# Biases and residual of a quantized feed-forward layer summed in PSUM by products with diagonal matrices

**Trace summary.** One profiled execution on the slowest core, in us unless ns is written; L12 is line 12 of the kernel. 1 busy time (PEld: TensorE's weight loads), 2 busy tenths in 40 slices (PEclk: granted clock), 3 DMA queues, 4 the chain that ended last, 5 costly groups with the idle time before them and its releaser, 6 DMA issues. The chain is left out here.

```text
span 881.6 us, 14285 instructions
## 1 busy us (share of the span) xinstructions
PE 659.0 (75%) x4054; PEld 534.1 (61%) x4055; DVE 547.5 (62%) x1448; ACT 339.3 (38%) x880; POOL 266.0 (30%) x443
## 2 busy tenths in 40 slices
PE   3824980256565435899999985269999999999992
PEld 3722540113232223678888874169999999999992
DVE  4568899799999945677888755723333333333331
ACT  5475982077777742566666661000000000000000
POOL 5400230133233101122222201324444444444431
PEclk9999996556666657899999997579999999999997
DMA  8213110300000001000000004946666666665643
GB/s 295 63 35 116 29 24 0 126 0 1 1 0 1 1 0 49 1 19 26 25 26 25 25 31 150 309 167 170 187 183 180 182 178 178 179 178 178 179 124 109
DMA packets 47354, 82.72 MB, mean 94 GB/s; under 512 B 10739, under 2 KB 34091, under 8 KB 46987
## 3 DMA queue, kind: packets, MB, share of 16 engines
q1 hardware_dynamic: 38627, 69.86, 24.7%
q0 software_dynamic: 7488, 10.23, 5.7%
q10 hardware_dynamic: 1184, 1.98, 0.7%
HBM read 69.45 MB, written 13.01 MB: 94 GB/s over the span
## 5 line engine op out<-in xcount | busy, mean ns | idle before, releaser
L1796 PEld LDWEIGHTS banks<-arena,early 128*128 128x128 f32 x1248 | 146.9, 194 | 3.6 <-issue 1.7
L1796 PE MATMUL banks<-arena,early 128*128 128x128 f32 x1248 | 147.4, 277 | 1.1 <-ACT arena L1770 1.1
L1807 PE MATMUL banks<-late,arena 128*128 x624 | 141.0, 379 | 0.0
L1770 ACT ACTIVATE arena<-banks 128x256 f32<-128x256 f32 x39 | 14.9, 383 | 289.1 <-PE banks L1786 289.1
L1807 PEld LDWEIGHTS banks<-late,arena 128*128 128x128 f32 x624 | 115.6, 190 | 14.1
L1829 DVE TENSOR_TENSOR arena<-banks,arena 128x1024 f32<-128x1024 f32 x39 | 47.8, 1224 | 112.9 <-PE banks L1796 112.9
L1758 POOL DMA_INDIRECT sum_dram<-arena x39 | 63.7, 1632 | 29.2 <-POOL arena L1756 28.4
L1202 ACT ACTIVATE arena<-banks,arena 128x77 f32<-128x77 f32 x192 | 58.9, 328 | 1.8 <-DVE arena L1382 1.8
L1837 DVE TENSOR_TENSOR arena<-banks,keep 128x256 f32<-128x256 f32 x39 | 16.6, 424 | 68.6 <-PE banks L1807 68.6
L1274 PE MATMUL banks<-late,arena 128*128 128x384 f32 x128 | 51.7, 552 | 7.4 <-ACT arena L1188 5.1
L916 PE MATMUL banks<-keep,arena 128*128 128x128 bf16 x128 | 16.1, 304 | 45.9 <-ACT arena L872 45.9
(11 more groups left out here) (279 smaller groups left out, 1359.0 us busy)
## 6 DMA issues: line engine op xcount, KB each, us to landing
early<-in_L_ffn_W_dram SPq DMA_DIRECT2D x39, 1024.0 KB, 5.1
late<-in_L_ffn_W_dram SPq DMA_DIRECT2D x8, 1024.0 KB, 12.3
sum_dram<-keep SPq DMA_DIRECT2D x17, 128.0 KB, 1.7
keep<-in_x_dram SPq DMA_DIRECT2D x4, 512.0 KB, 9.5
arena<-in_L_ffn_w_dram SPq DMA_DIRECT2D x2, 1024.0 KB, 11.7
y_dram<-keep SPq DMA_DIRECT2D x16, 128.0 KB, 1.7
out_dram<-sum_dram SPq DMA_DIRECT2D x4, 512.0 KB, 5.5
early<-early SPq DMA_DIRECT2D x35, 38.0 KB
```

What stands on the lines that cost most here:

```text
L1796: mm = pe.matmul(h_ps[p][:, j, :], w1[p][:, k, j * P:(j + 1) * P], xT[p][:, k * P:(k + 1) * P], start=(k == 0), stop=(k == KD - 1))
L1807: mm = pe.matmul(y_ps[p], hT[p][:, k * P:(k + 1) * P], w2[:, bass.ds(of[2], 1), k, :].rearrange("p e d -> p (e d)"), start=(k == 0), stop= ...
```

**Old kernel.**

- time, median of 3 runs: 882.41 us (874.87 to 884.18)
- profiled execution: 883.5 us, span 881.6 us
- TensorE busy, whole span: 659.0 us (75%), weight loads 534.1 us (61%)
- VectorE busy, whole span: 547.5 us (62%)
- ScalarE busy, whole span: 339.3 us (38%)
- GpSimd busy, whole span: 266.0 us (30%)
- mean granted TensorE clock: 0.868

**Task.**

```python
def act_quant_fake(x):
    scale = 127.0 / jnp.clip(jnp.max(jnp.abs(x), axis=-1, keepdims=True), 1e-05)
    return jnp.clip(jnp.round(x * scale), -128.0, 127.0) / scale

def weight_quant_fake(w):
    scale = 1.0 / jnp.clip(jnp.mean(jnp.abs(w)), 1e-05)
    return jnp.clip(jnp.round(w * scale), -1.0, 1.0) / scale

def bitlinear(x, w, b):
    return jnp.einsum('btd,hd->bth', act_quant_fake(x), weight_quant_fake(w)) + b

h = layernorm(x, ln1_g, ln1_b)
h = bitlinear(h, w1, b1)                       # 256 -> 1024
h = jax.nn.gelu(h, approximate=False)
h = layernorm(h, ln2_g, ln2_b)
h = bitlinear(h, w2, b2)                       # 1024 -> 256
...
x = x + jnp.tanh(g_xattn[0]) * aligned(ctx_1024, _layernorm(x))
x = x + jnp.tanh(g_ffn[0]) * h                 # h of _layernorm(x); x is 8 x 256 rows of 256
```

**Change tried.**

`aligned` first multiplies the identity by the tile's rows into bank 0 and then adds the mask product, whose mask now holds the gate's tanh; ScalarE copies the sum back to the tile (`keep_x`), and VectorE's `add_aligned` goes. `up` and `down` end with one more product each, of a diagonal matrix (the inverse of the factor, on the diagonal) with the bias rows, so that the bias stands in PSUM in the product's own scale; ScalarE makes the diagonals from the identity (`diagonal1`, `diagonal2`), VectorE the inverses (`if1`, `if2`). `hidden` goes, and gelu reads PSUM with the factor as its scale; `add_out` goes, and `add_x2` reads PSUM with a factor that holds the tanh. `f1` gets four buffers. The orders of VectorE's and ScalarE's lists change. The matrices, the identity, the biases and the tile's rows are f32, the other operands of `up` and `down` bf16.

```diff
--- before.py
+++ after.py
@@ -765,12 +765,14 @@
         return [arena.take(parts, cols, dtype) for _ in range(2)]
     h, hq, hqT = pair(D), pair(D, BF16), arena.take(P, D, BF16)
     z, w, zq, zqT = pair(HID), pair(HID), pair(HID, BF16), arena.take(P, HID, BF16)
-    out1 = arena.take(P, D)
+    dg1, dg2 = pair(P), pair(P)
     mask = m.late.take(S, TQ)
     half_mask = m.late.take(S, TQ)
     junk = m.late.take(P, HID, BF16)
-    st1, mv1, r1, am1, inv1, sc1, f1 = pair(6), pair(2), pair(1), pair(1), pair(1), pair(1), pair(1)
-    sum2, neg2, sq2, r2, am2, inv2, sc2, f2 = (pair(1) for _ in range(8))
+    st1, mv1, r1, am1, inv1, sc1, if1 = pair(6), pair(2), pair(1), pair(1), pair(1), pair(1), pair(1)
+    f1 = [arena.take(P, 1) for _ in range(4)]
+    sum2, neg2, sq2, r2, am2, inv2, sc2, f2, if2 = (pair(1) for _ in range(9))
+    unscale2 = arena.take(P, 1)
     magic, unmagic = arena.take(P, 1), arena.take(P, 1)
 
     HEAD = TILES
@@ -781,8 +783,8 @@
 
 
 
-    names = ("start mhalf mask E x1 st1 mv1 v1 r1 t1 h am1 inv1 sc1 f1 hr hq T1 hqT Z z g neg2 sq2 v2 r2 "
-             "t2 h2 am2 inv2 sc2 f2 zr zq T2 zqT Y y x2").split()
+    names = ("start mhalf mask E x1 st1 mv1 v1 r1 t1 h am1 inv1 sc1 f1 if1 dg1 hr hq T1 hqT Z g neg2 sq2 v2 r2 "
+             "t2 h2 am2 inv2 sc2 f2 if2 dg2 zr zq T2 zqT Y x2 us2").split()
     q = {n: sem(n) for n in names}
 
     def work(t):
@@ -835,6 +837,20 @@
 
             act.wait_ge(q["start"], 2)
 
+            def keep_x(t, p):
+                wait(q["E"], t + 1)
+                act.activation(work(t), m.bank(0)[:, 0, 0:D], ACT.Copy).then_inc(q["x1"], 1)
+
+            def diagonal1(t, p):
+                wait(q["if1"], t + 1)
+                wait(q["Z"], t - 1)
+                act.activation(dg1[p], m.ident, ACT.Copy, scale=if1[p]).then_inc(q["dg1"], 1)
+
+            def diagonal2(t, p):
+                wait(q["if2"], t + 1)
+                wait(q["Y"], t - 1)
+                act.activation(dg2[p], m.ident, ACT.Copy, scale=if2[p]).then_inc(q["dg2"], 1)
+
             def scale1(t, p):
                 wait(q["sc1"], t + 1)
                 act.activation(h[p], h[p], ACT.Identity, bias=magic, scale=sc1[p]).then_inc(q["hr"], 1)
@@ -851,9 +867,12 @@
                    .then_inc(q["hqT"], 1)
 
             def gelu(t, p):
-                wait(q["z"], t + 1)
+                wait(q["Z"], t + 1)
+                wait(q["f1"], t + 1)
+                wait(q["t2"], t - 1)
                 wait(q["neg2"], t - 1)
-                act.activation(z[p], z[p], ACT.Gelu, accum_out=sum2[p]).then_inc(q["g"], 1)
+                act.activation(z[p], m.bank(2 + 2 * p, 2).rearrange("p n j -> p (n j)"), ACT.Gelu, scale=f1[t % 4],
+                               accum_out=sum2[p]).then_inc(q["g"], 1)
 
             def square(t, p):
 
@@ -876,8 +895,8 @@
                 wait(q["Y"], t)
                 act.activation(zqT, m.bank(6)[:, 0, :].bitcast(BF16), ACT.Copy).then_inc(q["zqT"], 1)
 
-            pipeline(act, [(copy1, 2), (gelu, 3), (copy2, 6), (square, 3), (scale1, 1), (round1, 1), (scale2, 5),
-                           (round2, 5)], TILES, HEAD)
+            pipeline(act, [(copy1, 2), (gelu, 3), (copy2, 6), (keep_x, 0), (square, 3), (scale1, 1), (round1, 1),
+                           (diagonal1, 1), (scale2, 5), (round2, 5), (diagonal2, 5)], TILES, HEAD)
 
         @block.tensor
         def _(pe):
@@ -888,8 +907,9 @@
                 b = t // 2 if isinstance(t, int) else (t - p) // 2
                 wait(q["mask"], (t // 2 if isinstance(t, int) else b) + 1)
                 wait(q["x1"], t)
+                pe.matmul(m.bank(0)[:, 0, 0:D], m.ident, work(t), start=True, stop=False)
                 pe.matmul(m.bank(0)[:, 0, 0:D], mask[:, p * P:(p + 1) * P],
-                          m.ctx[:, bass.ds(b, 1), :].rearrange("s b d -> s (b d)"), start=True, stop=True)\
+                          m.ctx[:, bass.ds(b, 1), :].rearrange("s b d -> s (b d)"), start=False, stop=True)\
                   .then_inc(q["E"], 1)
 
             def turn1(t, p):
@@ -902,11 +922,15 @@
 
             def up(t, p):
                 wait(q["hqT"], t + 1)
-                wait(q["z"], t - 1)
+                wait(q["g"], t - 1)
                 for n in range(2):
                     for k in range(KD):
-                        mm = pe.matmul(m.bank(2 + 2 * p + n)[:, 0, :], hqT[:, k * P:(k + 1) * P],
-                                       m.w1T[:, k, n * 512:(n + 1) * 512], start=(k == 0), stop=(k == KD - 1))
+                        pe.matmul(m.bank(2 + 2 * p + n)[:, 0, :], hqT[:, k * P:(k + 1) * P],
+                                  m.w1T[:, k, n * 512:(n + 1) * 512], start=(k == 0), stop=False)
+                wait(q["dg1"], t + 1)
+                for n in range(2):
+                    mm = pe.matmul(m.bank(2 + 2 * p + n)[:, 0, :], dg1[p], b1[:, n * 512:(n + 1) * 512],
+                                   start=False, stop=True)
                 mm.then_inc(q["Z"], 1)
 
             def turn2(t, p):
@@ -919,10 +943,12 @@
 
             def down(t, p):
                 wait(q["zqT"], t + 1)
-                wait(q["y"], t)
+                wait(q["x2"], t)
                 for k in range(HT):
-                    mm = pe.matmul(m.bank(7)[:, 0, 0:D], zqT[:, k * P:(k + 1) * P],
-                                   m.w2T[:, k, :], start=(k == 0), stop=(k == HT - 1))
+                    pe.matmul(m.bank(7)[:, 0, 0:D], zqT[:, k * P:(k + 1) * P], m.w2T[:, k, :],
+                              start=(k == 0), stop=False)
+                wait(q["dg2"], t + 1)
+                mm = pe.matmul(m.bank(7)[:, 0, 0:D], dg2[p], b2, start=False, stop=True)
                 mm.then_inc(q["Y"], 1)
 
             pipeline(pe, [(aligned, 0), (turn1, 2), (turn2, 6), (up, 2), (down, 6)], TILES, HEAD)
@@ -936,7 +962,8 @@
 
                 v0, v1 = (m.vT[:, k, bass.ds(b, 1)] for k in range(2))
                 wait(q["mask"], b)
-                dve.tensor_scalar(half_mask, m.iota[0:S, :], v0, None, ALU.is_ge).then_inc(q["mhalf"], 1)
+                dve.tensor_scalar(half_mask, m.iota[0:S, :], v0, m.tanh[0:S, 0:1], ALU.is_ge, ALU.mult)\
+                   .then_inc(q["mhalf"], 1)
                 wait(q["mhalf"], b + 1)
                 dve.scalar_tensor_tensor(mask, m.iota[0:S, :], v1, half_mask, ALU.is_le, ALU.mult)\
                    .then_inc(q["mask"], 1)
@@ -946,11 +973,6 @@
                     wait(q["E"], t + 1)
                     path_mask((t + 1) // 2)
 
-            def add_aligned(t, p):
-                wait(q["E"], t + 1)
-                dve.scalar_tensor_tensor(work(t), m.bank(0)[:, 0, 0:D], m.tanh[:, 0:1], work(t),
-                                         ALU.mult, ALU.add).then_inc(q["x1"], 1)
-
             def stats1(t, p):
                 wait(q["x1"], t + 1, alone=True)
                 wait(q["mv1"], t - 1, alone=True)
@@ -969,15 +991,17 @@
                 wait(q["am" + k], t + 1)
                 dve.tensor_scalar(inv[p], am[p], 1e-5, 1.0 / 127.0, ALU.max, ALU.mult).then_inc(q["inv" + k], 1)
 
-            def factors(t, p, k, inv, sc, f, wscale):
+            def factors(t, p, k, inv, sc, f, inverse, scale, unscale):
                 wait(q["inv" + k], t + 1)
                 dve.reciprocal(sc[p], inv[p]).then_inc(q["sc" + k], 1)
-                dve.tensor_tensor(f[p], inv[p], wscale, ALU.mult).then_inc(q["f" + k], 1)
+                dve.tensor_tensor(f, inv[p], scale, ALU.mult).then_inc(q["f" + k], 1)
+                wait(q["sc" + k], t + 1)
+                wait(q["dg" + k], t - 1)
+                dve.tensor_tensor(inverse[p], sc[p], unscale, ALU.mult).then_inc(q["if" + k], 1)
 
             def center1(t, p):
                 wait(q["r1"], t + 1)
                 wait(q["hq"], t - 1)
-                wait(q["z"], t - 1)
                 dve.scalar_tensor_tensor(h[p], work(t), mv1[p][:, 0:1], g1, ALU.subtract, ALU.mult)\
                    .then_inc(q["t1"], 1)
 
@@ -995,14 +1019,8 @@
                 unit(t, p, "1", am1, inv1)
 
             def factors1(t, p):
-                factors(t, p, "1", inv1, sc1, f1, m.wscale[:, 0:1])
-
-            def hidden(t, p):
-                wait(q["Z"], t + 1)
-                wait(q["f1"], t + 1)
-                wait(q["t2"], t - 1)
-                dve.scalar_tensor_tensor(z[p], m.bank(2 + 2 * p, 2).rearrange("p n j -> p (n j)"), f1[p], b1,
-                                         ALU.mult, ALU.add).then_inc(q["z"], 1)
+                wait(q["g"], t - 3)
+                factors(t, p, "1", inv1, sc1, f1[t % 4], if1, m.wscale[:, 0:1], m.wscale[:, 2:3])
 
             def center2(t, p):
                 wait(q["neg2"], t + 1)
@@ -1025,24 +1043,20 @@
                 unit(t, p, "2", am2, inv2)
 
             def factors2(t, p):
-                factors(t, p, "2", inv2, sc2, f2, m.wscale[:, 1:2])
-
-            def add_out(t, p):
+                factors(t, p, "2", inv2, sc2, f2[p], if2, unscale2, m.wscale[:, 3:4])
+
```

(17 more changed lines are left out.)

**After the run.** Change in run time: +6.8%.

The changed kernel takes 931.02 us (929.99 to 931.62, four runs); the kernel before has a median of 878.64 us over four runs (868.57 to 884.18). The ratio is 1.068, with a 95% interval of 1.061 to 1.075: slower by 5 to 7%, where 870 us was forecast.

What follows compares the result with a forecast made beforehand. VectorE's work set the 9.1 us turn; afterwards ScalarE would be longest, with waits 8.4 us a turn. Saving 0.7 us over some 16 turns, 11 us, plus about 1 us in the drain, took 882.4 us to 870 us, range 861 to 881.

Steps and rivals of the forecast that it cites:

- VectorE's relief: First feed-forward stage: VectorE, whose work was the 9.1 us period, would need about 7.4 us a turn.
- ScalarE as the next limit: First feed-forward stage: ScalarE's work would go from 7.1 to 8.1 to 8.3 us a turn, making it the longest engine.
- the path that was counted over two turns: Transpose through both layers to output sum, then VectorE's next scale factors: 17 to 18 us, 8.5 to 9 us a turn.
- TensorE's products: f32 products of six times 256 columns, 0.43 us each: 2.6 us on top of 5.2 us, 7.8 us still fitting.
- The slower rival: f32 products at half clock, in series with the output sum: 0.6 us more in 16 turns, 892 us; slower, chance 0.08.
- The clock: TensorE's clock stood at 0.59 in the first feed-forward stage; more work may raise it, no size given.

**Why the prediction was wrong.**

**The main cause.** The changed kernel is slower because its order of steps closes a loop within one turn: output sum, mean and variance of a new tile (`gather1`), the reciprocal root on GpSimd (`rstd1`), `mean2` behind it in GpSimd's list (it turns gelu's sum into the mean that the squares subtract), squares, roundings, transposes, both products, output sum. In the trace each turn is exactly this chain, 13.65 us, where it was 9.1 us before. With `mean2` put ahead of `rstd1` on GpSimd, and nothing else changed, the same kernel took 870.96 us instead of 931.02 us, and a turn 7.93 us.

**VectorE's relief: right.** The prediction took VectorE from 9.1 to 7.4 us a turn, waits included. It had been busy for 19.22 of 20 us, 8.7 us of a turn. In the changed kernel it was busy for 10.01 of 20 us, 6.8 us of a turn of 13.65 us; with the GpSimd swap 17.01 of 20 us, 6.7 us of 7.93 us.

**ScalarE as the next limit: right, once the loop is open.** The prediction had 8.1 to 8.3 us of work for it and took 8.4 us for the turn. With the GpSimd swap ScalarE was busy for 19.17 of 20 us, 7.6 us of a turn of 7.93 us, so its work was forecast 0.5 us too high. That this kernel's 870.96 us is the forecast's 870 us is partly luck: the turn is 0.5 us shorter than forecast, but 16 turns of 9.11 - 7.93 = 1.18 us would be 19 us, and the stage became 14.0 us shorter. In the changed kernel itself ScalarE was busy for 22.01 of 40 us, so its load was not what limited it.

**The step that failed: the path that was counted over two turns.** The prediction followed the new path from the transposes through both layers to the output sum, and from there through VectorE to the next scale factors; that spans two turns, and 17 to 18 us of it made 8.5 to 9 us each. The turn of 7.93 us with the GpSimd swap shows that this path was not the limit. It did not follow what stands behind the output sum in VectorE's list. `gather1` had moved from the middle of the list to its end, behind a step that waits for TensorE's last product, and GpSimd's list has the step that waits for `gather1` ahead of `mean2`, a step that was ready. Each engine works its list in order, so `mean2` came 6.9 us after gelu's sum, its only input, and ScalarE's squares waited 5.93 us for it. The diff shows the one list and the kernel before the other, and it takes both. With `gather1` moved to the end of the list in the kernel before, and no new product, a turn took 11.54 us and the kernel 910.20 us, 2.7% more than without that move; with the GpSimd swap alone in the kernel before, the turn stayed at 9.11 us. And `gather1` set back ahead of the output sum in the changed kernel gave 893.03 us only, since it still stood behind a step that waits for ScalarE's last rounding: a loop of 10.53 us through the same link.

The Trainium skill, "TensorE: Matmul & The Clock Gate", section "Architectural detail: the array is 16× 32×32, not 1× 128×128", says that the queues of VectorE and ScalarE, and that of each core of GpSimd, are strictly first in, first out. The trace agrees: `mean2` started at 265.80 us, right behind `rstd1`, although its input was there at 258.94 us.

**TensorE's products: sized too small, and not the cause.** The prediction took 0.43 us for an f32 product of 256 columns, 2.6 us for all of a tile. But 0.43 us (10.4 us for 24 records) was the busy time of one record, and each f32 product leaves two: the code issues 32 bias products of 512 columns, the profile lists 64. They were busy for 45.0 us, 2.8 us a tile; with the bias of the second layer, 10.5 / 16 = 0.66 us, and the identity product, 2 x 7.2 / 24 = 0.60 us, that is 4.1 us a tile. The Trainium skill, "FP8 and Floating Point Precision", section "TensorE Precision Notes", says that a true f32 product takes four passes through the array; the trace agrees: with the GpSimd swap, at a granted clock of 0.91 from 240 to 260 us, `up`'s four bf16 products of 512 columns started at 255.94 us, its two f32 ones of 512 columns at 256.82 us and the next step at 258.53 us, which is 0.22 and 0.86 us each, 3.9 times. The slower rival that the prediction named put these products in series with the output sum, with 892 us. They are in series, but they only lengthen the loop: with them left out and the order kept, a turn still took 10.94 us and the kernel 901.22 us, 1.8% more than the kernel before. With the loop open they added 0.13 us to a turn (7.93 against 7.80 us).

**The clock: it rose a little in the stage, as was thought possible, and did not make up for the loop.** In five stretches of 20 us from 200 to 300 us, 0.59 to 0.74 of TensorE's full speed had been granted, and 0.69 to 0.79 was granted after the change; with the GpSimd swap it was 0.79 to 0.92. The clock is not what opened the loop: with the swap and without the bias products it was 0.59 to 0.89, and the turn 7.80 us.

The turn of 11.54 us with `gather1` last in the kernel before was above the 10 to 11 us expected of it. Its trace shows two reasons. The granted clock from 200 to 300 us was 0.61 to 0.67, and `down`'s products took 14.7 / 9 = 1.63 us a tile, where the changed kernel had 1.04 us. And in a turn in which the mask's two passes came ahead of it on VectorE, the output sum started 0.51 us behind the end of `down` (263.75 and 263.24 us), where it was 0.04 us in the turn ahead of that. What each is worth over all turns stays open.

**What to carry to other kernels.**

When a change moves steps within the fixed list of an engine, follow for each moved step what stands ahead of it in its list, what waits for that, and who waits for the moved step on the other engines, down to steps that stand behind a waiting one and need nothing of it; then add up every chain that returns to its start in one turn, not the one that the change is about. A profile in which no engine is full and the turn has become longer points to such a chain, and the waits name its links: here two waits of 10.4 and 5.9 us in each turn. The cure can be a list on an engine that the change never touched, with almost no work of its own: GpSimd was busy for 2.65 of the 20 us in question.

**What the runs showed of the hardware.**

GpSimd's `mean2`, one value for each of 128 partitions, took 1.09 us in the mean of 12 in the kernel before (13.0 us, 200 to 300 us) and 0.23 us in the mean of 10 in the changed kernel (200 to 340 us). In the kernel before it began at 254.14 us, just behind the start of a VectorE pass over 1,024 f32 columns (254.05 us, 1.28 us long), and ended at 255.41 us, just behind that pass. What the two engines share there was not tested.
